# Turning a head's negated row maxima on VectorE and sending them by DMA, with the output turned by transposes

**Profile.** How to read it: one execution, slowest core, us unless ns; L and a number is a source line. 1 busy time by engine, 2 the same in 40 slices (tenths; PEclk the granted TensorE clock), 3 DMA queues, 4 the chain that set the end, 5 groups by cost and what they waited for, 6 DMA issues and landing times.

```text
span 1920.0 us, 39207 instructions
## 1 busy us (share of the span) xinstructions
PE 1806.7 (94%) x11714; PEld 767.9 (40%) x11714; DVE 1519.4 (79%) x1768; ACT 1382.7 (72%) x2688; POOL 482.4 (25%) x884
## 2 busy tenths in 40 slices
PE   6573999999999999999999999999999999999888
PEld 5222999998782222222222222222222222222226
DVE  5763444445649999999999999999999999999933
ACT  4122555554348888888888888888888888888783
POOL 0475000000001344354453444511111111111310
PEclk9796999999999999999999999999999999999899
DMA  8587332222103111111111111100101101001002
GB/s 296 179 252 220 109 96 92 88 87 88 34 17 113 38 32 44 34 38 39 31 42 35 35 42 31 41 24 21 28 20 25 24 20 29 20 24 25 11 1 88
DMA packets 98639, 120.54 MB, mean 63 GB/s; under 512 B 18820, under 2 KB 72708, under 8 KB 97556
## 3 DMA queue, kind: packets, MB, share of 16 engines
q1 hardware_dynamic: 92436, 103.01, 18.3%
q0 software_dynamic: 6144, 16.79, 2.8%
HBM read 72.77 MB, written 46.40 MB: 62 GB/s over the span
## 4 chain that ended last, share of the span: by engine, by line
PE 87%; DVE 4%; issue 3%; ACT 3%; DMA 2%; SPq 1%; POOL 0%; ACTq 0%; DVEq 0%
PE banks L1073 26%; PE banks L1064 22%; PE banks L1027 11%; PE banks L1152 10%; PE banks L1130 9%; PE banks L1174 3%; ACT o_raw L666 2%; PE banks L984 1%; PE banks L1238 1%; DVE row_half L842 1%; PE banks L1112 1%; ACT arena_t L689 1%; SPq L383 1%; DVE arena_q L784 1%; DVE arena_q L779 1%
## 5 line engine op out<-in xcount | busy, mean ns | idle before, releaser
L842 DVE TENSOR_REDUCE row_half<-banks 128x2 f32<-128x1024 f32 x1024 | 1210.6, 1219 | 66.1 <-PE banks L1027 60.7
L689 ACT ACTIVATE arena_t<-banks 128x512 f32<-128x512 f32 x2048 | 1070.0, 603 | 160.7 <-PE banks L1064 160.5
L1064 PE MATMUL banks<-qk_ring 50*128 50x512 bf16 x2048 | 584.1, 387 | 10.6 <-ACT arena_t L689 7.2
L1073 PE MATMUL banks<-arena_t,v_ring 128*17 128x512 f32 x4096 | 543.9, 603 | 5.6 <-ACT arena_t L689 0.2
L1027 PE MATMUL banks<-qk_ring 48*128 48x512 bf16 x2048 | 421.1, 384 | 4.0 <-DVE row_half L842 3.5
L1064 PEld LDWEIGHTS banks<-qk_ring 50*128 50x128 bf16 x2048 | 141.6, 93 | 672.9 <-ACT arena_t L689 555.3
L493 POOL TENSOR_TENSOR inv_sum<-inv_sum,half_factor 128x16 f32<-128x16 f32 x64 | 13.8, 215 | 1235.4 <-DVE inv_sum L922 1235.4
L645 ACT ACTIVATE arena_t<-banks 128x512 f32<-128x512 f32 x128 | 76.6, 598 | 165.9 <-PE banks L1130 156.1
L1130 PE MATMUL banks<-rows_parts,w_parts 128*128 128x512 f32 x768 | 186.2, 398 | 2.0 <-POOL w_parts L472 2.0
L1152 PE MATMUL banks<-w_parts,hidden_parts 128*128 128x256 f32 x1536 | 188.1, 284 | 0.0
L1152 PEld LDWEIGHTS banks<-w_parts,hidden_parts 128*128 128x128 f32 x1536 | 185.3, 192 | 0.1
(11 more groups left out here) (127 smaller groups left out, 1036.2 us busy)
## 6 DMA issues: line engine op xcount, KB each, us to landing
qk_ring<-q_stack SPq DMA_DIRECT2D x768, 16.0 KB
slot_rows<-arena_r SPq DMA_DIRECT2D x8, 1024.0 KB, 9.0
arena_r<-slot_rows SPq DMA_DIRECT2D x16, 512.0 KB, 4.7
expert_rows<-arena_r SPq DMA_DIRECT2D x16, 512.0 KB, 3.2
q_stack<-arena_q SPq DMA_DIRECT2D x24, 256.0 KB
k_stack<-arena_q SPq DMA_DIRECT2D x24, 256.0 KB
qk_ring<-k_stack SPq DMA_DIRECT2D x128, 48.0 KB
v_heads<-arena_v SPq DMA_DIRECT2D x4, 1088.0 KB, 7.0
```

Source lines behind the costliest of these rows:

```text
L689: nc.scalar.activation(probs[:, kt % PSLOTS, q, :], banks[:, ST_BANKS[ring_place(4 * kt + q) % 3], :], ACT.Exp).then_inc(exp_done, 1)
L842: nc.vector.tensor_reduce(halves[:, :, j // 2], banks[:, pair:pair + 2, :], AX.X, ALU.max, negate=True).then_inc(smax_done, 1)
L1064: pe.matmul(banks[:, ST_BANKS[place % 3], :], qk_ring[rows, k % SLOTS, 1, kt * P:(kt + 1) * P], qk_ring[rows, k % SLOTS, 0, qh * CH:(qh + ...
L1073: mm = pe.matmul(banks[QUAD * q:QUAD * q + VP, OT_BANK, :], v_ring[:, k % SLOTS, kt, :], probs[:, kt % PSLOTS, q, :], start=(kt == 0), sto ...
```

**Timings so far.**

| | us |
|---|---|
| median of 3 runs (1917.24 to 1920.37) | 1919.76 |
| the profiled execution | 1921.88 |
| its span | 1920.0 |
| TensorE busy (94%) | 1806.7 |
| VectorE busy (79%) | 1519.4 |
| ScalarE busy (72%) | 1382.7 |
| GpSimd busy (25%) | 482.4 |

**Task.**

```python
def sdpa(qi, ki):
    s = jnp.einsum('bnhd,bmhd->bhnm', qi, ki) * scale
    p = jax.nn.softmax(s, axis=-1)
    return jnp.einsum('bhnm,bmhe->bhne', p, v)
a1 = sdpa(q[:, :, :, 0], k[:, :, :, 0])
a2 = sdpa(q[:, :, :, 1], k[:, :, :, 1])
o = a1 - lam * a2
o = _rms_norm(o, sub_norm_w, EPS) * (1.0 - LAMBDA_INIT)
...
x = x + attention(xn) + ffn(xn)
```

**Change tried.** The split into two BF16 parts moves from VectorE to GpSimd. VectorE then transposes the 128 x 32 result in four 32 x 32 squares from SBUF to SBUF, after reduction 11 of the step, and SyncE sends it by eight DMAs of 64-byte pieces in place of two of 256-byte pieces. The transpose of the maxima on TensorE and its copy on ScalarE go. The output is turned by four plain 128 x 128 transposes in place of four matmuls against a selection of the identity's columns, and ScalarE picks the columns that are used as it copies them.

```diff
-        neg_rows = sb("neg_rows", [NEG * 2 * TB, 2, P], BF16)
+        neg_blocks = sb("neg_blocks", [P, 2, QUAD], BF16)
+        NEG_DMAS = 2 * P // QUAD
...
             def neg_rows_in(g, k):
 
-                sp.wait_ge(neg_copied, g + 1)
+                sp.wait_ge(neg_turned, g + 1)
                 for s in range(2):
-                    sp.dma_start(qk_ring[HALF * s + STACK:HALF * s + SROWS, k, 0, :],
-                                 neg_rows[NEG * TB * s:NEG * TB * (s + 1), k % 2, :]).then_inc(neg_in[k], 16)
+                    rows = qk_ring[HALF * s + STACK:HALF * s + SROWS, k, 0, :].rearrange("r (t b i) -> r t b i", b=P // QUAD, i=QUAD)
+                    for b in range(P // QUAD):
+                        first = QUAD * b + NEG * TB * s
+                        sp.dma_start(rows[:, :, b, :], neg_blocks[first:first + NEG * TB, k % 2, :]).then_inc(neg_in[k], 16)
...
+            def neg_split(g):
+
+                whole = row_neg[:, g % 2, :].rearrange("p (s t) -> p s t", s=2)
+                pool.wait_ge(neg_joined, g + 1)
+                if g >= 2:
+                    pool.wait_ge(neg_turned, g - 1)
+                nc.gpsimd.tensor_tensor(neg_parts[:, g % 2, :, 0, :], whole, ones_bf[:, 0:2 * TB].rearrange("p (s t) -> p s t", s=2),
+                                        ALU.mult).then_inc(neg_ready, 1)
+                pool.wait_ge(neg_ready, 2 * g + 1)
+                nc.gpsimd.tensor_tensor(neg_parts[:, g % 2, :, 1, :], whole, neg_parts[:, g % 2, :, 0, :],
+                                        ALU.subtract).then_inc(neg_ready, 1)
+
+            neg_split(0)
+            neg_split(1)
             for g in range(G):
+                if g + 2 < G:
+                    neg_split(g + 2)
                 scale_heads(g)
                 square_sums(g)
...
-                nc.scalar.copy(o_turned_sb[:].rearrange("p c q w -> p (c q w)"), banks[:, TURN_BANK, 0:TURN_COLS]).then_inc(o_taken, 1)
+                nc.scalar.copy(o_turned_sb[:], banks[:, TURN_BANK, :].rearrange("p (c q w) -> p c q w", c=4, q=4)[:, :, :, 0:VP]).then_inc(o_taken, 1)
...
                         if 4 * kt + q == TURN_AT:
-                            if not static(g) or g + 1 < G:
-                                neg_copy(g + 1, k + 1)
                             if not static(g) or g > 0:
                                 take_o(g - 1)
...
+            def neg_turn(g, k):
+
+                dve.wait_ge(neg_ready, 2 * g + 2)
+                if static(g):
+                    from_first(dve, neg_in[(k - 2) % SLOTS], NEG_DMAS * 16 * ((g - 2) // SLOTS + 1) if g >= 2 else 0)
+                else:
+                    dve.wait_ge(neg_in[(k - 2) % SLOTS], NEG_DMAS * 16 // SLOTS * (g - 2 - (k - 2) % SLOTS) + NEG_DMAS * 16)
+                nc.vector.transpose(neg_blocks[:, k % 2, :], neg_parts[:, k % 2].rearrange("p s a t -> p (s a t)")).then_inc(neg_turned, 1)
...
                         if j == 8:
                             neg_join(g + 1, k + 1)
-                        if j == 9:
-                            neg_high(g + 1, k + 1)
-                            neg_low(g + 1, k + 1)
+                        if j == 11:
+                            neg_turn(g + 1, k + 1)
...
-            picked = ident[:].rearrange("p (q r) -> p q r", q=4)[:, :, 0:VP]
-
             def turn_o(g):
                 pe.wait_ge(o_copied, g + 2)
                 for c in range(4):
-                    mm = pe.matmul(banks[:, TURN_BANK, c * 4 * VP:(c + 1) * 4 * VP], o_raw[:, c * P:(c + 1) * P], picked,
-                                   start=True, stop=True)
+                    mm = pe.transpose(banks[:, TURN_BANK, c * P:(c + 1) * P], o_raw[:, c * P:(c + 1) * P], ident[:])
                 mm.then_inc(o_turned, 1)
 
-            def turn_entry(g, k):
+            def turn_entry(g):
 
                 pe.wait_ge(exp_done, 32 * g + TURN_AT - 3 + 1 + len(ST_BANKS))
                 if not static(g) or g > 0:
                     turn_o(g - 1)
-                if not static(g) or g + 1 < G:
-                    turn_neg(g + 1, k + 1)
...
             def attention_step(g, k):
                 if static(g):
-                    pe.wait_ge(neg_in[k], 32 * (g // SLOTS + 1))
+                    pe.wait_ge(neg_in[k], NEG_DMAS * 16 * (g // SLOTS + 1))
                 else:
-                    pe.wait_ge(neg_in[k], 32 // SLOTS * (g - k) + 32)
+                    pe.wait_ge(neg_in[k], NEG_DMAS * 16 // SLOTS * (g - k) + NEG_DMAS * 16)
```

More of the change, by code:

```diff
@@ L187, in build_program @@
         TURN_BANK = ST_BANKS[TURN_AT % 3]
-        TURN_COLS = 4 * 4 * VP
         DOWN_BANKS = (2, 5, 6, 7)
-        neg_turned = [banks[:, bank, :].bitcast(BF16)[0:NEG * 2 * TB, 2 * TURN_COLS:2 * TURN_COLS + P] for bank in (TURN_BANK, EARLY_PAIR)]
         x_in = [sem(f"x_in{i}") for i in range(4)]
@@ L244, in build_program @@
         neg_ready = sem("neg_ready")
-        neg_psum = sem("neg_psum")
-        neg_copied = sem("neg_copied")
+        neg_turned = sem("neg_turned")
         st_psum = sem("st_psum")
@@ L612, in _ @@
             act.sem_inc(gelu_done, 2)
[L615 to L622, removed]
             def rows_t_high(n):
@@ L640, in expert_step @@
                 n = 4 * turn + k
-                if static(turn) and k == 2:
-                    neg_copy(0, 0, 1)
                 for f in range(FC):
@@ L888, in expert_step @@
                         smax(k // 2, k // 2, TB * (k % 2) + f, EARLY_PAIR)
+                        if k == 2 and f == 1:
+                            neg_turn(0, 0)
                     dve.wait_ge(hidden_high, FC * n + f + 1)
@@ L892, in expert_step @@
                                             ALU.subtract).then_inc(hidden_ready, 1)
-                if early:
-                    early_rows(k)
+                if early and k == 1:
+                    neg_join(0, 0)
                 if not (static(turn) and 2 * turn + k // 2 == E - 1):
@@ L1047, in turn_taken @@
                     pe.wait_ge(o_taken, g)
-                if not static(g) or g + 1 < G:
-                    pe.wait_ge(neg_copied, g + 2)
             def scores_t(g, k, kt, q):
@@ L1075, in pv @@
                 mm.then_inc(pv_done, 1)
[L1077 to L1080, removed]
             def head_arrived(g, k):
@@ L1093, in early_maximum @@
                     head_arrived(g, g)
-                if k == 2 and f == 0:
-                    turn_neg(0, 0, 1)
-                    pe.wait_ge(neg_copied, 1)
                 pe.wait_ge(smax_done, 16 * g + j + 2)
@@ L1199, in attention_step @@
                         if 4 * kt + q == TURN_AT:
-                            turn_entry(g, k)
+                            turn_entry(g)
                         scores_t(g, k, kt, q)
```

**Effect.** New time over old: 1.0892, so slower.

The changed kernel takes 2090.91 us (2085.81 to 2093.27, 4 runs) against 1919.15 us before: a ratio of 1.0892, with a 95% interval of 1.0869 to 1.0916. That is 172 us more.

What follows compares the result with a forecast made beforehand. VectorE's row maxima were taken to set the pace; late rows make a head 21.5 us against 20.0, about 90 us over some 62 heads, slightly less with partial overlap: 1990 us, 8 times in 10 between 1905 and 2060.

Steps and rivals of the forecast that it cites:

- What bounds the kernel: In the 64 attention heads, VectorE's row maxima set the pace: 16 reductions take 18.9 us of a period of about 20.0.
- The gain of the shorter turn: At a head's turn, dropping the small transpose, its copy and two VectorE operations saves 0.3 to 0.6 us a head.
- The late rows: At a head's start, eight transfers at 0.627 us an issue through one queue bring the rows after the score matmul needs them.
- A cheaper issue of 0.39 us: On the transfer queue, smaller transfers issue in about 0.39 us, rows land in time, about 1893 us; faster had chance 0.20.
- The way from a head's first score matmul to VectorE's transpose of the maxima: Within a head: 0.65 us to the first reduction, 12 reductions (14.2 us), then join, gap and square turn (0.5 us together).
- The resulting period: Per head, start through reductions, turn, seven further issues and last transfer: 21.5 us against 20.0, so 1.5 us more.
- The overlap: Across some 62 heads, a partial overlap makes the loss of about 90 us a little less.
- GpSimd: Between join and turn, its split has over 3 us, so should not bind, apart from a few microseconds beside large normalizations.

**Why the direction was right and the size wrong.**

The forecast was 1990 us, with a range of 1905 to 2060; measured were 2090.9 us, 31 us above the range. The direction held, and so did its reason, that the rows of maxima land late. That the wait for them would slow TensorE's clock was not in the forecast, and that is the step that failed most.

- **What bounds the kernel.** VectorE's row maxima were taken to set the pace of a head, at 1.18 us a reduction and 18.9 us of about 20.0. The runs agree, but none tested it by itself: with two transfers of constant rows in place of the eight, a head takes 19.67 us, and VectorE is busy for 1154.9 of the 1200 us from 600 to 1800, while the chain that ended last lies for 86% on TensorE.
- **The gain of the shorter turn** and of two VectorE operations less, put at 0.3 to 0.6 us a head or 20 to 38 us in all. The size held: with VectorE's transpose of the maxima and the eight transfers 2.4 us earlier and nothing else altered, the kernel took 1894.5 us, and with two transfers of constant rows 1890.4 us, 24 and 28 us below the 1918.6 us that the kernel before took beside them. Which part of the change gives it was not separated.
- **The late rows.** Eight issues at 0.627 us were expected to make the rows land after TensorE needs them. That held, almost to the number: an issue takes 0.611 us, and from the start of VectorE's transpose to the next head's first matmul it is 6.6 us, where 0.2 for the transpose, 4.4 for seven issues and 1.8 for the last transfer, 6.4 us, had been summed. The issue time of a small SBUF transfer in the trace of the kernel before was the right row to take. A cheaper issue of 0.39 us, named as what could make the change a gain after all, did not come.
- **The way from a head's first score matmul to VectorE's transpose of the maxima**, summed to 15.15 us: 0.65 to the first reduction, 12 reductions of 1.18 us, and 0.3 for join and gap. This is the term that failed most. It measured 16.6 us in most heads. It had been worked out with TensorE at its full clock, as every row of the kernel before showed it, but the wait that the same sum forecast leaves TensorE without a matmul for 2.5 us. In 43 of 60 heads the granted clock then falls to 0.50 for some 3 us of the new head, and VectorE has to wait for the maxima matmuls: in a stretch of 1.6 us at 0.50 it was busy for 0.53. With ten extra matmuls filling the wait, the granted clock stayed at 1.00, that way was 15.4 us, and the kernel took 2027.4 us, 63.5 us less.
- **The resulting period**, 21.5 us a head in the forecast: 21.96 us with the filled wait, 23.2 us in most heads without. With the clock kept by the filled wait, the time is inside the range.
- **The overlap.** The sum, 1.5 us over 62 heads on top of 1919.8, gave some 2013 us; about 23 us were taken off for a partial overlap, without a row for it. None showed: with the wait filled, the 15.37 us to the transpose and the 6.59 us from there to the next head's first matmul add up to the whole period of 21.96 us. This and the 0.46 us a head by which the period was put too low are why that run, too, lies above 1990 us.
- **GpSimd**, which now splits the maxima into two parts, was expected not to bind but for a few microseconds. It did not: VectorE waited 1.5 us in the whole run for the split.

The main cause, then: SyncE issues the eight transfers of a head's maxima one after the other, 5.2 us in all, after reduction 11 of a head's 16 (counted from 0), and TensorE, which needs the last of them to begin the next head, waits 2.5 us. Issued two reductions earlier, the same eight transfers leave a kernel of 1894.5 us, 196 us faster. Set against the run with two transfers of constant rows (1890.4 us), the loss of 200.5 us divides into 63.5 us, taken back by filling the wait, that go to the clock (43 heads at about 1.3 us make 55), and 137 us that go to the wait itself: 62 heads of 2.3 us (21.96 less 19.67) make 142.

The page "TensorE: Matmul & The Clock Gate" of the Trainium skill, Part 1, says that the throttled clock is the default and that activity releases it. The 0.50 after the idle 2.5 us in 43 of 60 heads, and the 1.00 throughout with the wait filled, agree. The page "DMA: Bandwidth & Descriptors" of the Trainium skill, in its section "Anatomy of one DMA", gives for a transfer that GpSimd issues a fixed cost of about 2 us whatever its size, made up mostly of the wait for the receipt of the last write. The transfers here are issued by SyncE; the last of the eight took 1.75 us from the start of its issue to the first matmul that needs it, which is of the same order.

It stays open why 17 of 60 heads keep their full clock after an equal wait of 2.5 us. But for the start, they come regularly, one after every two or three heads that lose it; no run was made on it.

**What to carry to other kernels.**

Count small transfers by the time for which their queue is held by one issue, not by their bytes, and set their sum against the slack between the moment that the data is ready and the moment that the waiting engine has nothing else to do. The share of such issues in the chain that ended last is not their price: it was 13% in the changed kernel, and 14% with the same eight transfers issued 2.4 us earlier, 196 us faster. Where a change splits a transfer into several, start it earlier, by up to as much as the row of issues has grown: here 2.4 us were enough for a row grown from 1.3 to 5.2 us. And where a sum forecasts a wait of TensorE, price the matmuls behind the wait at the lower clock too: here that was 63.5 us beside the 137 of the wait itself.

**What the runs showed of the hardware.**

- A transfer of 1 KB in 64-byte pieces and one of 4 KB in 256-byte pieces, both from SBUF to SBUF, held SyncE's queue equally long: 611 and 617 ns in the median of all such issues of a kernel (512 after the change, 128 before).
- An idle stretch of TensorE of 2.5 us was enough for the granted clock to fall to 0.50 within the next 3 us, after matmuls had begun again, in 43 of 60 heads. Ten extra matmuls in the stretch, 0.31 us of idle time left ahead of them, kept it at 1.00 and made the kernel 63.5 us faster.
- A transpose of a 128 x 32 BF16 tile in 32 x 32 squares on VectorE took 0.20 us. Four plain transposes of 128 x 128 FP32 on TensorE took 0.65 us, where four FP32 matmuls against 68 columns, in eight instructions, took 1.11 us.
